# Adding a mask in place in PSUM before plain row maxima, in an attention stage on one core

## The edit

For each step m VectorE adds the mask in place to the own scores of both banks with one instruction (4 blocks of 128 columns), waits for it, and then takes one plain maximum over all 512 elements of each bank, in place of a plain maximum over the adapter's half and two fused additions with maximum per bank. The clamp to the lowest float moves from there into the two instructions that split the maxima; the sign of the second part changes, and so does a constant of the stacks. On TensorE and ScalarE the turn of the queries' first half (FQT0) goes ahead of the transpose of the maxima; ScalarE's copies of the adapter's projection go from quad 6 to quad 5; VectorE's adapter keys go ahead of the norm's statistics.

```diff
@@ -22,7 +22,7 @@
 
 P = 128
 FIRST = 0
-SETUP = 10
+SETUP = 12
 NSEQ = 8
 TOK = 128
 C = 256
@@ -833,6 +833,7 @@
                 self.onorm, self.osteps, self.oh = sem("at_onorm"), sem("at_o_steps"), sem("at_oh")
                 self.ol = sem("at_ol")
                 self.evac = sem("at_evacuated")
+                self.masked = sem("at_masked")
                 self.setup, self.vdone = sem("at_setup"), sem("at_values")
                 self.mask_in = [sem("at_mask_in0"), sem("at_mask_in1")]
                 self.mask_kept, self.mask_hi, self.mask_lo = sem("at_mask_kept"), sem("at_mask_hi"), sem("at_mask_lo")
@@ -964,8 +965,8 @@
                     pool.memset(tile, value).then_inc(self.setup, 1)
                 if 6 in which:
                     pool.wait_ge(self.setup, 4)
-                    pool.memset(KS[:, :, 24:27:2], 1.0).then_inc(self.setup, 1)
-                    pool.memset(AS[:, :, 25:28:2], 1.0).then_inc(self.setup, 1)
+                    for stack, at, value in ((KS, 24, 1.0), (AS, 25, 1.0), (KS, 26, -1.0), (AS, 27, -1.0)):
+                        pool.memset(stack[:, :, at:at + 1], value).then_inc(self.setup, 1)
                     pool.wait_ge(self.setup, 7)
                     pool.memset(ONES[:, 24:32], 1.0).then_inc(self.setup, 1)
 
@@ -1141,10 +1142,12 @@
                             self.project_a_tensor(pe, b + 2)
                         for m in pairs[1:]:
                             self.sq_tensor(pe, b + 1, 1 - par, m)
+                        if g == 6 and front:
+                            self.turn_tensor(pe, b + 2, [self.FQT0])
                         if g == 6 and maxima:
                             self.max_tensor(pe, b + 1)
                         if g == 6 and front:
-                            self.turn_tensor(pe, b + 2, [self.FQT0, self.FQT1])
+                            self.turn_tensor(pe, b + 2, [self.FQT1])
                         if g == 7 and front:
                             self.turn_tensor(pe, b + 2, [self.FKT0, self.FAT0])
 
@@ -1274,13 +1277,15 @@
                             self.adapter_scalar(act, b + 2)
                             self.project_v_scalar(act, b + 2)
                         if g == 5 and front:
+                            self.project_a_scalar(act, b + 2)
                             self.stack_q_scalar(act, b + 2)
                             self.stack_k_scalar(act)
+                        if g == 6 and front:
+                            self.turn_scalar(act, b + 2, par, [self.FQT0])
                         if g == 6 and maxima:
                             self.max_scalar(act, b + 1)
                         if g == 6 and front:
-                            self.project_a_scalar(act, b + 2)
-                            self.turn_scalar(act, b + 2, par, [self.FQT0, self.FQT1])
+                            self.turn_scalar(act, b + 2, par, [self.FQT1])
                         if g == 7 and front:
                             self.turn_scalar(act, b + 2, par, [self.FKT0, self.FAT0])
                             self.mask_scalar(act, b + 2, par)
@@ -1324,29 +1329,29 @@
                 assert st.n == self.RSTEPS, st.n
 
             def sq_vector(self, dve, b, par, k):
+                m = k // 2
                 r, g0 = self.max_heads(k)
-                if k == 0:
-                    dve.wait_ge(self.mask_in[par], 32 * (b // 2 + 1) if isinstance(b, int) else 16 * (b - par) + 32)
-                dve.wait_ge(self.sq, 16 * b + k + 1)
-                bank = ps[:, k % 2, :]
+                if k % 2 == 0:
+                    if k == 0:
+                        dve.wait_ge(self.mask_in[par], 32 * (b // 2 + 1))
+                    dve.wait_ge(self.sq, 16 * b + k + 2)
+                    own = ps[:, 0:2, :].rearrange("p k (j w s) -> p (k j) w s", j=2, w=2)[:, :, 0, :]
+                    dve.tensor_tensor(own, own, mask_q_sb[:, par, :].unsqueeze(1).to_broadcast([P, 4, TOK]), ALU.add
+                                      ).then_inc(self.masked, 1)
+                    dve.wait_ge(self.masked, 8 * b + m + 1)
                 part, at = g0 // 4, g0 % 4
-                dve.tensor_reduce(MX[:, r, part, 1, at:at + 2], bank.rearrange("p (j w s) -> p j w s", j=2, w=2)[:, :, 1, :],
-                                  AX_X, ALU.max)
-                for j in range(2):
-                    ins = dve.tensor_tensor_reduce(bank[:, 256 * j:256 * j + P], bank[:, 256 * j:256 * j + P],
-                                                   mask_q_sb[:, par, :], 1.0, LOWEST, ALU.add, ALU.max,
-                                                   MX[:, r, part, 0, at + j:at + j + 1])
-                ins.then_inc(self.sqread, 1)
+                dve.tensor_reduce(MX[:, r, part, :, at:at + 2].rearrange("p w j -> p j w"),
+                                  ps[:, k % 2, :].rearrange("p (j w s) -> p j w s", j=2, w=2), AX_X, ALU.max
+                                  ).then_inc(self.sqread, 1)
 
             def max_vector(self, dve, b):
 
                 dve.wait_ge(self.sqread, 2 + 16 * (b + 1))
                 parts = MXS[:].rearrange("p t h w n -> p w (t h) n")
                 mx = MX[:].rearrange("p t h a g -> p (t h) (a g)")
-                dve.tensor_scalar(parts[:, 0].bitcast(F32R), mx, -1.0, None, ALU.mult).then_inc(self.msteps, 1)
+                dve.tensor_scalar(parts[:, 0].bitcast(F32R), mx, LOWEST, -1.0, ALU.max, ALU.mult).then_inc(self.msteps, 1)
                 dve.wait_ge(self.msteps, b + 1)
-                dve.scalar_tensor_tensor(parts[:, 1], mx, -1.0, parts[:, 0], ALU.mult, ALU.subtract
-                                         ).then_inc(self.maxed, 1)
+                dve.scalar_tensor_tensor(parts[:, 1], mx, LOWEST, parts[:, 0], ALU.max, ALU.add).then_inc(self.maxed, 1)
 
             def out_vector(self, dve, b, part):
 
@@ -1423,12 +1428,12 @@
                             self.rope_vector(dve, b + 2)
                     if maxima:
                         self.max_vector(dve, b + 1)
+                    if front:
+                        self.adapter_keys_vector(dve, b + 2)
                     if stats_ahead:
                         self.norm.stats(dve, b + 3)
                         self.norm.aggregate(dve, b + 3)
                         self.norm.variance(dve, b + 3)
-                    if front:
-                        self.adapter_keys_vector(dve, b + 2)
 
                 body(0, 0, False, True, True, True)
                 for i in range(0, NSEQ // 2 - 2):
```

## The computation

```python
scores = jnp.einsum('bhqd,bhkd->bhqk', q, k) * inv_sqrt_d      # 32 heads of 8 channels
scores = scores + attention_mask                               # one 128 x 128 mask for each sequence
scores = jnp.maximum(scores, jnp.finfo(scores.dtype).min)
w = jax.nn.softmax(scores.astype(jnp.float32), axis=-1).astype(q.dtype)
attn_output = jnp.einsum('bhqk,bhkd->bhqd', w, v)
a_scores = jnp.einsum('bhqd,bhkd->bhqk', q, a_k) * inv_sqrt_d  # adapter keys, no mask
a_scores = jnp.tanh(gate) * jax.nn.softmax(a_scores.astype(jnp.float32), axis=-1).astype(q.dtype)
attn_output = attn_output + jnp.einsum('bhqk,bhkd->bhqd', a_scores, a_v)
```

## The kernel as it stood

| | before |
|---|---|
| median of 3 runs | 771.31 us (771.22 to 776.29) |
| profiled execution, its own time | 775.19 us |
| its span | 773.4 us |
| mean granted TensorE clock | 0.936 of full speed |
| PE / PEld busy | 659.5 us (85%) / 529.4 us (68%) |
| DVE / ACT / POOL busy | 447.5 us (58%) / 312.8 us (40%) / 187.3 us (24%) |
| chain that ended last, by engine | PE 63%, DVE 29%, ACT 3%, DMA 2%, issue 2%, POOL 1% |
| chain, lines of the maxima | DVE ps L1336 4%, DVE row_max L1333 4% |

### Profiler output for the unedited kernel

One profiled execution on the slowest core, in us unless ns is written; L12 is line 12 of the kernel. 1 busy time (PEld: TensorE's weight loads), 2 busy tenths in 40 slices (PEclk: granted clock), 3 DMA queues, 4 the chain that ended last, 5 costly groups with the idle time before them and its releaser, 6 DMA issues.

```text
span 773.4 us, 13922 instructions
## 1 busy us (share of the span) xinstructions
PE 659.5 (85%) x5384; PEld 529.4 (68%) x5384; DVE 447.5 (58%) x1427; ACT 312.8 (40%) x599; POOL 187.3 (24%) x222
## 2 busy tenths in 40 slices
PE   2866599999999865988888888888784999999998
PEld 1222389999999744656566666666553888888887
DVE  7999845555554336457574757575633445544553
ACT  2122044444544232463535363535342344444442
POOL 7565420000000032131313132221101222222222
PEclk9999799999999876899998999999896899999999
DMA  5343200000000000212021111111120000000000
GB/s 176 113 141 114 78 5 1 1 1 1 2 1 1 14 12 0 67 23 62 19 57 27 49 32 44 43 34 36 34 58 2 0 8 8 8 8 8 8 7 8
DMA packets 20833, 25.36 MB, mean 33 GB/s; under 512 B 2720, under 2 KB 16416, under 8 KB 20512
## 3 DMA queue, kind: packets, MB, share of 16 engines
q1 hardware_dynamic: 20768, 24.47, 11.1%
HBM read 19.75 MB, written 1.05 MB: 27 GB/s over the span
## 4 chain that ended last, share of the span: by engine, by line
PE 63%; DVE 29%; ACT 3%; DMA 2%; issue 2%; POOL 1%; SPq 1%; DVEq 0%; ACTq 0%; PEldq 0%
PE ps L83 16%; PE ps L85 14%; PE ps L84 14%; PE ps L1079 4%; DVE ps L1336 4%; PE ps L651 4%; DVE row_max L1333 4%; PE ps L1060 3%; DVE xn_then_rope L1357 3%; DVE w_lo L227 3%; PE ps L1041 3%; PE ps L1063 3%; DVE mixed_t L377 2%; DVE z L369 2%; PE ps L1022 2%
## 5 line engine op out<-in xcount | busy, mean ns | idle before, releaser
L83 PE MATMUL ps<-w_hi,xt_hi 128*128 128x352 f32 (+4 forms) x368 | 132.9, 361 | 3.0 <-DVE xt_lo L484 1.9
L84 PE MATMUL ps<-w_lo,xt_hi 128*128 128x352 f32 (+4 forms) x368 | 127.3, 346 | 0.0
L85 PE MATMUL ps<-w_hi,xt_lo 128*128 128x352 f32 (+4 forms) x368 | 127.2, 346 | 0.0
L610 ACT ACTIVATE silu_gate<-ps 128x176 f32<-128x176 f32 (+1 forms) x168 | 56.5, 338 | 140.6 <-PE ps L85 140.3
L1333 DVE TENSOR_REDUCE row_max<-ps 128x2 f32<-128x256 f32 x128 | 53.7, 420 | 97.3 <-PE ps L1041 97.3
L1260 ACT ACTIVATE probs<-ps 128x1024 f32<-128x1024 f32 x64 | 65.5, 1023 | 56.0 <-PE ps L1063 55.4
L83 PE MATMUL ps<-w_hi,hidden_t_hi 128*128 128x256 f32 (+1 forms) x272 | 81.9, 301 | 0.0
L83 PEld LDWEIGHTS ps<-w_hi,xt_hi 128*128 128x128 f32 x368 | 71.1, 193 | 10.8 <-DVE xt_lo L484 2.7
L84 PE MATMUL ps<-w_lo,hidden_t_hi 128*128 128x256 f32 (+1 forms) x272 | 76.2, 280 | 0.0
L85 PE MATMUL ps<-w_hi,hidden_t_lo 128*128 128x256 f32 (+1 forms) x272 | 76.2, 280 | 0.0
L85 PEld LDWEIGHTS ps<-w_hi,xt_lo 128*128 128x128 f32 x368 | 71.0, 193 | 6.0
(11 more groups left out here) (170 smaller groups left out, 1363.0 us busy)
## 6 DMA issues: line engine op xcount, KB each, us to landing
w_raw<-in_w_ffn SPq DMA_DIRECT2D x32, 404.0 KB, 3.3
q_blocks<-q_t SPq DMA_DIRECT2D x64, 48.0 KB
toeplitz<-in_toep SPq DMA_DIRECT2D x16, 128.0 KB, 2.0
residual<-in_x SPq DMA_DIRECT2D x2, 512.0 KB, 4.6
ctx_t<-in_ctx_t SPq DMA_DIRECT2D x1, 1024.0 KB, 6.7
wa_raw<-in_w_attn SPq DMA_DIRECT2D x1, 1024.0 KB, 4.9
q_blocks<-max_t SPq DMA_DIRECT2D x64, 8.0 KB
out<-residual SPq DMA_DIRECT2D x8, 128.0 KB, 1.7
```

Source lines behind the costliest of these rows:

```text
L83: pe.matmul(out, hi, w_hi, start=first, stop=False)
L84: pe.matmul(out, hi, w_lo, start=False, stop=False)
L85: return pe.matmul(out, lo, w_hi, start=False, stop=last)
L610: act.activation(self.silu_of(u), self.parts(u)[0], ACT.Silu).then_inc(self.silu, 1)
```

## Expected

Attention was taken as bound by the exchange between TensorE's score squares and VectorE's maxima; 15 us for longer pairs, less 5 absorbed and 6 for early turns, gave +4, so 775.5 us, range 765 to 784.

## Timing with the edit

New time over old: 1.0311, so slower.

The changed kernel takes 797.96 us (median of 4 runs, 795.57 to 799.66) against 773.75 us beside it (4 runs, 771.22 to 776.29): a ratio of 1.0311, 95% interval 1.0253 to 1.0368. It is slower, and outside the forecast range of 765 to 784 us.

What follows compares the result with a forecast made beforehand.

Steps and rivals of the forecast that it cites:

- The length of a pair: VectorE's maxima in attention: one addition and two 512-element reductions take 1.91 us against 1.59, taken as 0.35 us more per pair.
- the number of pairs: Attention's chain of waits: about 9% of the span, some 68 us, stands for 43 of 64 pairs, costing about 15 us.
- counter-case: Attention pairs have slack behind ScalarE's exponentials, only 15 cost 0.35 us; early turns save 12 us... about 764.5 us.
- The wait that was to absorb 5 us: Sequence end, VectorE's 1.52 us wait on GpSimd's weight subtraction: hides the last two pairs' 0.7 us, about 5 us saved.
- The early turns: TensorE's 1.30 us wait for adapter keys before the queries' second half goes: about 1 us in six sequences, 6 us.

## Afterwards

### Why the prediction was wrong

**Main cause.** The change makes VectorE slower at the one thing that TensorE waits for. A pair of banks held VectorE 1.59 us with four fused additions and two short reductions and holds it 1.94 us with one addition and two long reductions, though with 7 instructions fewer. With GpSimd's weight subtractions kept out of the way in both, the new maxima cost 22 us (782.9 us against 760.8 for the old maxima in the same order), and with 0.27 us of reduction taken out of each pair again 13.5 us came back. The arithmetic is in the sizes: two heads of own scores and two of adapter scores per bank are 512 elements. Before, VectorE went over each of them once, the own ones with addition and maximum in one pass. Now it goes over the own ones twice, 512 elements more per pair. Leaving out 256 elements shortened a pair from 1.94 to 1.67 us, so by estimate the 512 cost 0.54 us, and the 7 saved instructions gave back only 0.19 of it. The rest of the loss is 15 to 17 us of waits of VectorE for GpSimd (below); against both stands a gain of 16 us from the new order (measured with the old maxima, 1.6 us of it by the holds).

**The length of a pair was right, the number of pairs was not.** The prediction put a pair at 0.35 us more, and 0.35 was measured. It multiplied by 43 pairs, those that the chain's share stood for, and got 15 us; measured were 22 us, which is what all 64 pairs at 0.35 come to. A chain names one engine for each moment; a pair that is off it by less than the added time comes onto it. The profile lists 12 waits of TensorE for the maxima in the attention of the kernel before, 20.8 us in all, and 24 in the changed kernel, 29.7 us in all. So the step that failed first is a count taken from the kernel before, used as if slack did not shrink. The prediction's own counter-case, that only 15 pairs would pay, was further off.

That 22 us equals 64 pairs is in part chance. With the weight subtractions out of the way in both, the stretches of a sequence that hold the eight pairs are 2.4 us longer with the new maxima, of the 2.8 us that eight times 0.35 makes: some slack was left. Another 1.2 us lie in a stretch without maxima, between TensorE's transposes of x and the fifth pair, which takes 4.98 us with the new maxima and 3.77 with the old ones, at a granted clock of 0.53 against 0.73. The prediction had no term for it.

**The wait that was to absorb 5 us.** The first instruction of VectorE's split of the maxima took 1.5 us beside GpSimd's weight subtraction, 0.20 where none ran, and the prediction let the last two pairs' delay vanish in it. With the new maxima in the old order the split did fall from 1.79 to 1.20 us, 3.5 us over the six sequences in which the two meet (the prediction counted seven). But the same change moved ScalarE's adapter copies ahead of the queries' and keys' copies, and GpSimd, which works behind those, began its subtraction 4.8 us after the rotary products on VectorE in place of 3.6 (4.8 also in the new order with the old maxima, 3.6 with the new maxima in the old order). In the changed kernel it began 0.19 us after the split had begun instead of 0.43 before; the split's first instruction got through in 0.28 us, its second waited to the end, 1.84, and the whole was 2.16 us. The credit of 5 us became a debit of 2: the split took 0.37 us more in each of six sequences.

**The collision that was not foreseen.** The same trouble lay in wait at another place. The norm's scaling ran 0.36 us ahead of GpSimd's first weight subtraction of each sequence. Three longer pairs now lie ahead of the scaling and two ahead of that subtraction, whose start moved by 0.35 us less; so both start together, and the scaling takes 2.07 us in place of 0.41 in five of six sequences: 8 us. With that subtraction alone held until the scaling was done, the scaling was 0.41 us again and a sequence took 1.5 us less (the kernel: 792.5 us, a ratio of 1.022 in place of 1.031, with intervals that overlap). With both held the changed kernel took 782.9 us, 15 us less. The prediction had no term for this. It had seen one such wait in the trace and used it as a place to hide time in; it did not ask which other operation the delay would push into the next one.

**The early turns were worth more than forecast, and were lost.** The prediction gave them 6 us. With the old maxima the new order alone gains 14.6 us (762.5 against 777.1): the stretch from the split to the next sequence's first maxima falls from 9.3 to 7.6 us, and the split escapes the weight subtraction, 0.92 us in place of 1.79. With the new maxima the order is worth nothing that could be measured (798.4 us and a ratio of 1.030 in the old order, 798.0 and 1.031 in the new): it still shortens the first of these stretches, and lengthens the split.

From 777.1 us the way is: less 14.6 for the order, less 1.6 for the holds in it, 22.1 more for the new maxima under the holds, 15.0 more for taking the holds away, to 798.0. Each step is the difference of two neighbours, so that they close on 798.0 is no test. The last one goes across rounds: where the changed kernel took 798.0 the kernel before took 773.8 us, and by the ratios the step is 17 us. The two collisions priced one by one, 1.66 us in five scalings and 1.61 in six splits, make 18.

**What stays open.** When a pair was made 0.27 us shorter by leaving maxima out, 0.21 us for each pair came back (769.4 against 782.9 us), and about 2 us of the rest are a longer split. How the remainder divides between TensorE's clock and slack was not tried, nor why the clock is lower in the stretch before the fifth pair; and the wait of the addition for the second bank was not priced by itself.

### What to carry to other kernels

Fewer and larger instructions help an engine only if they do not go over more elements: count the passes over each element before counting instructions. When a delay of some tenths of a microsecond enters a pipelined loop, list for each engine the operations that run just ahead of a neighbour's long one, for a margin of 0.36 us was worth 1.66 us here. And price a delay on the critical exchange for every round too, not only for those that the old chain names (here 22 us against 15); test a reordering apart from the work that comes with it, for here the order alone was the better kernel.

### What the runs showed of the hardware

Some VectorE instructions wait for a GpSimd instruction that runs beside them, with no semaphore between them, until it is done. The scaling (one tensor from SBUF, 256 elements) took 2.07 us instead of 0.41; the first split instruction (one tensor from SBUF, 64 elements) 1.5 us instead of 0.20; the second (two tensors from SBUF) 1.84 instead of 0.23, and 0.69 beside a GpSimd subtraction of 0.73. Instructions with one input in PSUM and one in SBUF did not wait: in the changed kernel an addition of the mask that began 0.36 us into a weight subtraction took 0.70 us, where the mean of all is 0.694, and in the new order with the old maxima the adapter keys' subtraction, begun 0.04 us into one, took 0.41. Nor did the norm's statistics, which read one tensor from SBUF: 0.41 us, begun 0.38 us into one.

The Trainium skill, SBUF — State Buffer, section "Who interferes with whom", says that VectorE and GpSimd share one pair of SBUF ports, which the one that starts first holds for its whole instruction, and that a VectorE instruction contends for it if it has two SBUF inputs (against a GpSimd instruction that reads SBUF) or runs in a mode with two ports, which `tensor_scalar` can. The trace agrees for the second split instruction, which is of the first kind, and for those that did not wait. The scaling and the first split instruction are `tensor_scalar`, but whether they ran in a mode with two ports no run here shows: alone they took 0.41 us for 256 elements and 0.20 for 64, 1.1 ns for each further element, as much as a `tensor_tensor` (0.42 us for 256, 0.69 for 512), so no doubled rate is seen. Nor do the starts decide it to the last hundredth: the scaling's record began 0.01 us ahead of GpSimd's, and it waited; with 0.36 us of lead it took its 0.41 us.

TensorE's granted clock does not follow from its idle time alone. In the changed kernel TensorE was idle for 2.52 us just before the stretch behind the fourth pair, which then ran for 4.19 us at 0.50, the lower of its two levels (1.2 GHz). With both holds nothing was idle just before it, and it had 0.53 in the mean all the same. In the new order with the old maxima four sequences had 0.71 to 0.75 there and one 0.50, 4.98 us in place of 3.65 to 3.83, behind the same idle times to some hundredths (1.75 to 1.78 us before the fourth pair). What tipped it is open.
